# A mixture-of-experts, attention, mixture-of-experts kernel: weights sent by SyncE, pads and transposes in stages, a fifth split buffer, a new plan

**Profiler page.** The page is one execution under the profiler, slowest core; times in us unless marked ns, Lnnn a source line. Parts: engine busy times, 40 slices in busy tenths (PEclk is TensorE's granted clock), DMA queues, the critical chain, the costliest instruction groups (busy, mean ns, idle before and its releaser), DMA issues.

```text
span 922.0 us, 17647 instructions
## 1 busy us (share of the span) xinstructions
PE 726.3 (79%) x4673; PEld 433.7 (47%) x4673; DVE 580.3 (63%) x1655; ACT 516.3 (56%) x957; POOL 350.1 (38%) x372
## 2 busy tenths in 40 slices
PE   1652647997889897899888988789987789889972
PEld 0551324554445553555555555455544445545542
DVE  4578955432377785787878788787558233345554
ACT  2757732332549784888788786778653233333330
POOL 2376780000341166255462736251503000175533
PEclk9975678999999999999999999999999899999996
DMA  9941255555795487778697878876886665699996
GB/s 341 415 127 57 86 148 144 121 115 114 148 180 111 89 177 167 132 142 186 130 190 131 188 133 179 136 160 129 151 157 165 126 112 120 130 210 208 198 207 196
DMA packets 321833, 146.50 MB, mean 159 GB/s; under 512 B 289616, under 2 KB 310736, under 8 KB 320976
## 3 DMA queue, kind: packets, MB, share of 16 engines
q1 hardware_dynamic: 308592, 99.22, 54.5%
q0 software_dynamic: 12288, 33.57, 13.6%
q10 hardware_dynamic: 864, 12.58, 3.3%
HBM read 33.89 MB, written 41.94 MB: 82 GB/s over the span
## 4 chain that ended last, share of the span: by engine, by line
SPq 27%; DMA 20%; PE 19%; DVE 12%; issue 8%; ACT 8%; POOL 5%; ACTq 0%; POOLq 0%; DVEq 0%
PE B L1125 10%; SPq L986 8%; SPq L1003 6%; DMA t_gh<-t_gp 6%; PE B L1137 5%; SPq L979 5%; DMA t_hta<-t_s 4%; SPq L1011 3%; POOL hs L915 3%; DMA t_W<-t_W 3%; DMA t_ph<-t_s 3%; DMA t_ph<-t_p 2%; DVE t_th L1650 2%; PE B L1150 2%; ACT t_hp L1225 1%
## 5 line engine op out<-in xcount | busy, mean ns | idle before, releaser
L1125 PE MATMUL B<-t_W,t_ht 128*128 x1704 | 406.4, 385 | 36.5 <-DMA t_ht<-hs 17.5
L1125 PEld LDWEIGHTS B<-t_W,t_ht 128*128 128x128 f16 x1704 | 167.8, 99 | 217.2 <-issue 62.6
L1650 DVE SCALAR_TENSOR_TENSOR t_th<-B,t_K,t_th 128x512 f32<-128x512 f32 x142 | 105.9, 747 | 123.8 <-PE B L1125 111.5
L1137 PE MATMUL B<-t_W,t_gh 128*128 x1140 | 144.6, 277 | 33.0 <-DMA t_gh<-t_gp 28.6
L915 POOL DMA_INDIRECT hs<-t_s,t_POS x112 | 122.7, 1095 | 94.3 <-DVE t_POS L1553 65.5
L936 POOL DMA_INDIRECT t_hp<-ys,t_POSY x64 | 63.2, 987 | 246.8 <-DMA ys<-t_W 199.2
L1137 PEld LDWEIGHTS B<-t_W,t_gh 128*128 128x128 f16 x1140 | 109.4, 99 | 71.7 <-issue 46.9
L1256 ACT ACTIVATE t_th<-B,t_K 128x512 f32<-128x512 f32 x142 | 96.8, 683 | 72.1 <-PE B L1125 66.0
L1272 ACT ACTIVATE t_W<-B 128x256 f32<-128x256 f32 x142 | 52.8, 375 | 102.9 <-PE B L1137 99.0
L1265 ACT ACTIVATE t_gp<-t_th 128x512 f16<-128x512 f32 x95 | 59.2, 623 | 75.8 <-DVE t_th L1650 56.7
L1656 DVE TENSOR_TENSOR t_gp<-t_th,t_gp 128x512 f16<-128x512 f32 x95 | 67.4, 709 | 46.3 <-ACT t_gp L1265 46.1
(11 more groups left out here) (196 smaller groups left out, 906.4 us busy)
## 6 DMA issues: line engine op xcount, KB each, us to landing
ys<-t_W SPq DMA_DIRECT2D x142, 128.0 KB
t_W<-wk ACTq DMA_DIRECT2D x6, 2048.0 KB, 20.1
t_X<-x SPq DMA_DIRECT2D x8, 512.0 KB, 8.0
out<-t_X SPq DMA_DIRECT2D x7, 512.0 KB, 4.2
hs<-t_ph SPq DMA_DIRECT2D x18, 128.0 KB, 1.7
t_ht<-hs SPq DMA_TRANSPOSE x142
hs<-t_s,t_POS POOLq DMA_INDIRECT x112
t_gh<-t_gp SPq DMA_TRANSPOSE x95, 3.3
```

Of the source, the lines that this page charges most:

```text
L1125: t = eng.matmul(B[b][:], HT[n % 3][:, (2 * hl + db) * 128:(2 * hl + db) * 128 + 128], W16[:, bass.ds(expert[n] * 4096 + (db * 2048 + wl * ...
L1137: t = eng.matmul(B[b][:, 0:256], GH[n % 3][:, gl, fb * 128:fb * 128 + 128], W16[:, bass.ds(expert[n] * 2048 + (W2OFF + wl * 1024 + fb * 25 ...
L1650: eng.scalar_tensor_tensor(out=th[:], in0=B[b1][:], scalar=K[:, 7:8], in1=th[:], op0=ALU.mult, op1=ALU.mult).then_inc(free[b1], 1)
```

**Starting point.**

| what | value |
|---|---|
| time, median of 3 runs (lowest, highest) | 918.8 us (913.73, 922.99) |
| the profiled execution, its span | 923.77 us, 922.0 us |
| TensorE (PE) busy | 726.3 us, 79% |
| VectorE busy | 580.3 us, 63% |
| ScalarE busy | 516.3 us, 56% |
| GpSimd busy | 350.1 us, 38% |
| up matmuls, L1125 | 406.4 us |
| down matmuls, L1137 | 144.6 + 72.4 us |
| chain that ended last | SyncE issues 27%, DMA 20%, PE 19%, DVE 12% |

**Computes.**

```python
# x: 8 x 512 x 256 float32, so 4096 tokens of 256
x = x + 0.5 * ffn(layernorm(x))      # layer 0
x = x + attention(layernorm(x))
x = x + 0.5 * ffn(layernorm(x))      # layer 1

def ffn(xf):                          # 8 experts, 512 hidden, top 2
    probs = softmax(xf @ gate_w.T)
    weights, idx = top_k(probs, 2); weights /= weights.sum(-1)
    x1 = silu(einsum('td,efd->tef', xf, w1))
    x3 = einsum('td,efd->tef', xf, w3)
    out_all = einsum('tef,edf->ted', x1 * x3, w2)
    return sum over the two experts of weights * out_all

def attention(x):                     # per block of 512 tokens
    A = adjacency of the 8 most similar earlier tokens (x @ x.T)
    score = where(A, (x @ W_q.T) @ (x @ W_k.T).T / sqrt(32), -1e9)
    msg = softmax(score) @ x
    return gelu((mix * x + (1 - mix) * msg) * gain + bias) * scale
```

**Modification.** SyncE issues the six weight transfers right behind x; before, ScalarE did so once the sixth part of x was there. The nine writes of zero rows (`pads`) are nine stages of the plan instead of one. The transpose of a block for attention (`ht`) is two stages, one for each half. The two float32 tiles `sim` become one, which before the attention serves as a fifth split buffer for the first norms; what used to lie in them at the start (`wqs`, `diag`) moves into `P16`. Layer 1's tables are computed after 16, 24 and 32 token tiles instead of 12, 20 and 32. The planner's durations, transfer loads and priorities are other numbers, and so is the order it makes; the score stage of a later first group waits for an earlier group's positions.

```diff
 PARTS = (((0, 8), (1, 8), (1, 12), (1, 16), (1, 20), (1, 24), (1, 28), (1, 32)),
-         ((0, 12), (0, 20), (1, 20), (1, 24), (1, 28), (1, 30), (1, 31), (1, 32)))
-KNOWN = ((8, 32), (12, 20, 32))
+         ((0, 16), (0, 24), (1, 24), (1, 28), (1, 30), (1, 31), (1, 32)))
+KNOWN = ((8, 32), (16, 24, 32))
...
-    "heads": ("DVE", 1.9, 0), "sum": ("PE", 0.9, 0), "scale": ("DVE", 3.5, 0), "wh": ("ACT", 1.06, 0),
+    "heads": ("DVE", 1.9, 0), "sum": ("PE", 0.65, 0), "scale": ("DVE", 3.5, 0), "wh": ("ACT", 1.06, 0),
...
-DMA = {"load": 0.8, "gt": 1.6, "turn": 1.6, "ht": 3.2, "pt": 0.4, "store": 0.35, "fetch": 0.85, "scatter": 0.85, "out": 0.35}
+DMA = {"load": 0.8, "gt": 1.6, "turn": 1.6, "ht": 1.6, "pads": 0.35, "pt": 0.4, "store": 0.35, "fetch": 1.1, "scatter": 1.0, "out": 0.35}
...
-TWO = 80
+TWO = 100
-SPREAD = 0
+SPREAD = 1
...
-    s16 = [Lease(i) for i in range(4)]
+    s16 = [Lease(i) for i in range(5)]
...
-                yield Want("pads", (L,), (("table", (L, k)),), gives=(of(("pz", L), ph),))
+                for i in range(9):
+                    yield Want("pads", (L, i), (("table", (L, k)),), gives=(of(("pz", L), ph),) if i == 8 else ())
...
-            yield from scores(2 * g + s, ("gb", 0, g) if s == 0 else None, o)
+            yield from scores(2 * g + s, ("gb", 0, g) if s == 0 else None, o, (("rpos", (0, g - 2)),) if g > 1 else ())
...
-        yield Want("ht", (b,), (("low", (8 + b, 1)), ("scatter", (0, 3, 7)), ("heads", ())),
+        yield Want("ht", (b, 0), (("low", (8 + b, 0)), ("scatter", (0, 3, 7)), ("heads", ())),
                    ((("hta", b), s16[3], ("att", b), 1),))
+        yield Want("ht", (b, 1), (("low", (8 + b, 1)),))
...
+            for i in range(6):
+                eng.dma_start(W[:, 4 * i + 2:4 * i + 6, :], wk_d[:, 4 * i:4 * i + 4, :]).then_inc(d_w[i], 16)
             eng.dma_start(lg[:], lg_d).then_inc(d_lg, 16)
             eng.dma_start(bias[:], bias_d).then_inc(d_bias, 16)
...
-                    eng.dma_start(hs_d[L][SPARE:SPARE + 128, :], zrow).then_inc(d_pad, 16)
-                    e.wait_ge(s_padi, L + 1)
-                    for i in range(8):
-                        row = eng.value_load(PADI[0:1, i:i + 1], min_val=0, max_val=SPARE - 128)
+                    if i == 0:
+                        eng.dma_start(hs_d[L][SPARE:SPARE + 128, :], zrow).then_inc(d_pad, 16)
+                    else:
+                        e.wait_ge(s_padi, L + 1)
+                        row = eng.value_load(PADI[0:1, i - 1:i], min_val=0, max_val=SPARE - 128)
                         eng.dma_start(hs_d[L][bass.ds(row, 128), :], zrow).then_inc(d_pad, 16)
...
-            e.wait_ge(d_x[5], 16)
-            for i in range(6):
-                eng.dma_start(W[:, 4 * i + 2:4 * i + 6, :], wk_d[:, 4 * i:4 * i + 4, :]).then_inc(d_w[i], 16)
```

More of the change, by code:

```diff
@@ L108 @@
     "stats": ("DVE", 0.72, 0), "aggr": ("DVE", 0.6, 0), "root": ("POOL", 1.1, 0), "shift": ("DVE", 0.1, 0),
-    "normal": ("ACT", 1.97, 0), "nhi": ("ACT", 1.23, 0), "low": ("DVE", 0.68, 0), "turn": ("SP", 1.25, 2.4),
-    "flip": ("PE", 0.55, 0), "flop": ("ACT", 1.05, 0),
+    "normal": ("ACT", 1.97, 0), "nhi": ("ACT", 1.23, 0), "low": ("DVE", 0.68, 0), "turn": ("SP", 1.25, 3.3),
+    "flip": ("PE", 0.8, 0), "flop": ("ACT", 1.05, 0),
     "score": ("PE", 0.25, 0), "rcopy": ("DVE", 0.25, 0), "rtop": ("DVE", 1.4, 0), "rsel": ("DVE", 1.75, 0),
@@ L113 @@
     "scatter": ("POOL", 2.35, 2.5), "count": ("PE", 0.2, 0), "table": ("DVE", 3.6, 0), "ypos": ("DVE", 4.8, 0),
-    "zero": ("POOL", 0.5, 0), "pads": ("SP", 9.0, 2.5), "load": ("SP", 1.25, 2.2), "which": ("PE", 0.05, 0), "up": ("PE", 1.3, 0),
+    "zero": ("POOL", 0.5, 0), "pads": ("SP", 0.95, 2.5), "load": ("SP", 1.22, 2.6), "which": ("PE", 0.05, 0), "up": ("PE", 1.3, 0),
     "tanh": ("ACT", 0.6, 0), "gate": ("DVE", 0.66, 0), "high": ("ACT", 0.53, 0), "glow": ("DVE", 0.61, 0),
-    "gt": ("SP", 1.27, 2.4), "down": ("PE", 1.32, 0), "evict": ("ACT", 0.27, 0), "store": ("SP", 0.6, 2.0),
-    "fetch": ("POOL", 2.3, 2.8), "join": ("DVE", 0.93, 0), "ht": ("SP", 1.4, 3.2), "qk": ("PE", 1.3, 0),
+    "gt": ("SP", 1.27, 2.8), "down": ("PE", 1.32, 0), "evict": ("ACT", 0.27, 0), "store": ("SP", 0.6, 2.0),
+    "fetch": ("POOL", 2.3, 2.8), "join": ("DVE", 0.93, 0), "ht": ("SP", 1.25, 3.3), "qk": ("PE", 1.3, 0),
     "qkout": ("ACT", 0.5, 0), "qklow": ("DVE", 0.65, 0), "sim": ("PE", 0.0, 0), "sco": ("PE", 0.0, 0),
     "top": ("DVE", 0.0, 0), "veil": ("ACT", 0.0, 0), "mask": ("DVE", 0.0, 0), "exp": ("ACT", 0.0, 0),
-    "mix": ("ACT", 0.4, 0), "phi": ("ACT", 0.0, 0), "plo": ("DVE", 0.0, 0), "pt": ("SP", 1.2, 2.4),
+    "mix": ("ACT", 0.4, 0), "phi": ("ACT", 0.0, 0), "plo": ("DVE", 0.0, 0), "pt": ("SP", 1.2, 2.9),
     "msg": ("PE", 0.0, 0), "blend": ("DVE", 0.4, 0), "affine": ("POOL", 1.6, 0), "gelu": ("ACT", 0.97, 0),
@@ new lines @@
+    "fetch": 0.53, "join": 0.9, "stats": 1, "aggr": 3.6, "root": -0.55, "shift": 1.54, "normal": -0.05, "nhi":
+    0.55, "low": 1.51, "ht": 1.37, "qk": 0.97, "qkout": 0.6, "qklow": 0.67, "sim": 0, "sco": -0.17, "top": 0.26,
+    "veil": 0.64, "mask": 2.86, "exp": 0.19, "mix": -0.37, "phi": 0.38, "plo": 1.66, "pt": 2.07, "msg": 0.24,
+    "blend": 0.99, "affine": -1.25, "gelu": 2, "resid": -0.06, "turn": 0.86, "score": -0.38, "rcopy": 0.48,
+    "rtop": 3.46, "rsel": 0.18, "rexp": 0.95, "rweight": -0.55, "rank": 0.94, "rpos": 1.33, "scatter": -0.37,
@@ L141 @@
+    "out": -1.5, "count": -0.06, "table": 2.19, "zero": 3.61, "pads": 0.36, "ypos": -0.85, "sum": -0.93,
+    "scale": -1.14, "small": 1.87, "heads": 0.38, "wh": 0.08, "wl": -0.17, "gain": 2.64, "mixed": -0.05,
+    "minus": 1, "expo": -0.55, "plus": 0.3, "loga": 1.11, "factors": 2, "load": 0.41, "which": -0.9, "up": 0.3,
+    "down": -0.73, "tanh": 0.12, "gate": 1.24, "high": -0.03, "glow": 2.4, "gt": 0.3, "evict": 0.1, "store":
+    0.66}
 EARLY = {
-    "stats": 0.6, "aggr": 0.87, "root": -0.4, "shift": 0.43, "normal": -0.89, "nhi": 1, "low": 0.81, "flip":
@@ L143 @@
-    -0.12, "flop": -0.16, "score": 0.74, "rcopy": 0.53, "rtop": 0.06, "rsel": 0.3, "rexp": -1.19, "rweight":
-    -0.09, "rank": 0.48, "rpos": 0, "scatter": -1.5}
+    "stats": 0.22, "aggr": 0, "root": 1, "shift": -0.14, "normal": 0.12, "nhi": 0.4, "low": 0.09, "flip": 0.43,
+    "flop": 0.17, "score": -0.63, "rcopy": 2, "rtop": -0.29, "rsel": -0.23, "rexp": 1.53, "rweight": -2.42,
+    "rank": 0.55, "rpos": 0.3, "scatter": -0.44}
 HEAD = {
-    "load": 0.34, "which": 0, "up": 0.38, "down": 0.16, "tanh": 0.7, "gate": 0.08, "high": 4.52, "glow": 0.6,
@@ L147 @@
-    "gt": 0, "evict": 4.53, "store": -0.61}
+    "load": -0.4, "which": 0.78, "up": 3.19, "down": 1.15, "tanh": 0, "gate": 0.42, "high": 3.87, "glow": 1.42,
+    "gt": 0.53, "evict": 0.56, "store": 0.23}
 TAIL = {
-    "fetch": -0, "join": -0.42, "load": 0.5, "which": 0.77, "up": 0, "down": 0, "tanh": 0, "gate": 1.81, "high":
-    3.34, "glow": 0.89, "gt": -0.14, "evict": -0.79, "store": 3}
+    "fetch": -1.43, "join": 0.25, "load": 0.22, "which": -0.77, "up": 0.38, "down": 0.16, "tanh": 0.38, "gate":
@@ L151 @@
+    2, "high": 3.06, "glow": 1, "gt": -0.65, "evict": 1, "store": -0.06}
 NORM = ("stats", "aggr", "root", "shift", "normal", "nhi", "low", "turn", "score", "flip", "flop")
@@ L311, in there @@
     def there(i):
-        return 4.5 + 1.6 * i
+        return 5.2 + 1.9 * i
     def sums():
         for k in range(24):
-            yield Want("sum", (k,), (21.5 + 6.0 * (k // 4),), chain=False)
+            yield Want("sum", (k,), (21.0 + 6.2 * (k // 4),), chain=False)
     def scales():
@@ L357, in norm, with scores @@
         yield Want("low", (n, 1), gives=() if 8 <= n < 16 else (of(("hp", n), hp),))
-    def scores(n, gb, o):
+    def scores(n, gb, o, before=()):
         P.streams.append(turns(n))
         for h in range(2):
-            yield Want("score", (n, h), (("small", ()), ("flop" if n < 8 else "turn", (n, h))), takes=((gb, bank[o], n, 1),) if gb and h == 0 else (),
+            yield Want("score", (n, h), (("small", ()), ("flop" if n < 8 else "turn", (n, h))) + before, takes=((gb, bank[o], n, 1),) if gb and h == 0 else (),
                        gives=(of(("gt", n, h), ph),))
@@ L448, in attend @@
     def attend(b):
-        yield Want("ht", (b,), (("low", (8 + b, 1)), ("scatter", (0, 3, 7)), ("heads", ())),
+        yield Want("ht", (b, 0), (("low", (8 + b, 0)), ("scatter", (0, 3, 7)), ("heads", ())),
                    ((("hta", b), s16[3], ("att", b), 1),))
+        yield Want("ht", (b, 1), (("low", (8 + b, 1)),))
         for m in range(2):
-            yield Want("qk", (b, m), (("ht", (b,)),) + (() if b == 0 else (("sco", (b - 1, 3)),)),
+            yield Want("qk", (b, m), (("ht", (b, 1)),) + (() if b == 0 else (("sco", (b - 1, 3)),)),
                        ((("qk", b, m), work, ("qk", b, m), 1),))
@@ L469, in sims_of @@
         for i in range(4):
-            yield Want("sim", (b, i), (("ht", (b,)),), ((("bs", b, i), bank[5], 0, 1),), us=0.06 + 0.325 * (i + 1))
```

(37 more changed lines are left out.)

**Predicted.** The prediction took TensorE to bound the kernel for most of its length, from 160 to 860 us. Its terms summed to 13 to 18 us, about 15 off 918.8: 904 us, range 889 to 921 us.

**Effect.** Run time went up by 2.2%.

The changed kernel takes 939.46 us (median of 10 runs, 934.78 to 943.79) against 919.62 us (913.16 to 924.66) for the kernel before on the same chip; the ratio is 1.0224, with a 95% interval of 1.0188 to 1.026. The forecast of 904 us, faster by over 1%, missed by 35 us and on the wrong side.

What follows compares the result with a forecast made beforehand.

Steps and rivals of the forecast that it cites:

- the later tables and the spread of the final gathers: Layer 1's tile counts known later (16 and 24) and final gathers spread over the tiles: a gain of 1 to 2 us.
- The rival named: SyncE's eight added issues, loads behind in attention, second-layer tiles starting later: start's gain lost, 930 us; slower by over 1%: 0.11.
- The start: Kernel start: SyncE sending weights takes 3.7 us off the chain, fifth split buffer frees first norms; 3 to 4 us for both.
- The pads: Layer 1, from 705.81 us: pad writes cut into stages let a transpose slip in between, against a 6.9 us wait; 5 to 6 us.
- layer 0's pads: Layer 0's 9.2 us stall: also waits for scatters and the last pad, which the cut does not spare; 1 to 2 us.
- Attention in halves: Attention blocks, 11.6 us of TensorE waits: the first half's transpose can go earlier; 3 to 4 us back, against eight more SyncE issues.

**Why the prediction was wrong.**

**Main cause.** The tables of layer 1 at 16, 24 and 32 token tiles instead of 12, 20 and 32 cost more than everything else of the change brings: put alone into the kernel before, they took it from 918.16 us to 946.73 us (ratio 1.0327, 1.0253 to 1.0402), and the whole change took it to 939.46 us (ratio 1.0224). What the runs explain of it lies at the far end of the layer. A gather of a token tile may start only when every expert tile that can hold its rows is stored, and without a whole table at 20 the first 20 token tiles wait for expert tile 54 instead of 46. In the changed kernel layer 1's first gather started at 848.8 us instead of 801.7 us (843.4 us in the kernel before with only the gathers delayed). GpSimd needs 64 gathers at 1.25 us or a little more each; it made them with less than 1 us of waits, the last at 931.1 us, so the start of the first one set the end. In the kernel before it had 3 left when the last tile was stored, and 19 with only the gathers delayed. That delay alone took the kernel to 938.88 us (ratio 1.0142, 1.0062 to 1.0222), though TensorE's last tile began at 907.4 us as before (906.5 us). Leaving out 16 gathers at the end of that run brought it to 924.36 us (ratio 1.005).

**The step that failed.** The prediction put the later tables and the spread of the final gathers down as a gain of 1 to 2 us. It is a loss of 28.6 us for the tables, by medians, put alone into the kernel before. The spread changes nothing: the planner makes the same order with it at 0. The prediction read TensorE at four fifths busy as the bound all the way to the end and did not look at what has to follow the last tile. The gate of a gather stands in the function that gives the last tile, not in the diff's own lines. The page before had it too: GpSimd waited 199.2 us for stores and was then busy 39.11 us of the 60 us up to 860 us, with 23.05 us more behind.

**The rival named took another path.** The prediction feared that the larger first table would let layer 1's tiles start late and that SyncE's added issues would hold loads back. A later start is there: with the tables alone layer 1's first up tile begins at 540 us instead of 513 us, and TensorE is busy for 79.43 us instead of 86.17 us between 500 and 600 us. In the profiled execution it was made up for, as the last down tile began at 906.1 us against 906.5 us. The tables alone cost 28.6 us and the late gathers alone 20.7 us by medians, 3.3% and 1.4% by ratios. What lies between them, 8 us by medians and 17 us by ratios, is not placed, so a part for the later start is not excluded. Added issues are not the cause: with all the new transfers and the old order the kernel took 916.25 us (ratio 0.9983, 0.9947 to 1.0019).

**The start.** The prediction put 3 to 4 us down for it. ScalarE's waiting and issuing, 3.7 us, was expected to leave the chain, and did: the first norm began at 11.30 us instead of 17.05 us, the scatters 7.2 us earlier. The step from there to the end failed. SyncE waits, in its order, for the last split of the weights, which began at 123.5 us in both, so the first transpose of a gate product was issued at 124.83 us and 124.82 us. Under the old order the same transfers brought that issue to 116.86 us, so it is the new order that held the splits back. The changed kernel's trace has a hole in the splits between 101 and 111 us, in which VectorE waits 4.74 us for TensorE; that this is the whole reason is argued and not tried.

**The pads.** The prediction expected 5 to 6 us from cutting layer 1's pad writes into stages, so that a transpose slips in between. That was right as a local reading and wrong for the end. TensorE's wait of 6.9 us is gone, and the stretch from 77% to 80% of the matmul work, in which the pad writes stood, took 21.2 us instead of 31.9 us. But six of the nine pad writes now come behind it, the last at 760.15 us, and the stretch up to 85% of the work took 54.9 us instead of 47.5 us. With the pads put back together in the changed kernel these two stretches took 29.4 us and 46.6 us instead of 21.2 us and 54.9 us, nearly the same sum, and the kernel took 935.63 us, no more than with them cut (ratios 1.019 and 1.0224, intervals that overlap). The cut moved the stall and did not take it away. The 1 to 2 us for layer 0's pads did not come either: TensorE's wait of 9.2 us there is one of 14.0 us in the changed kernel.

**Attention in halves.** TensorE's waits for the transpose of each attention block fell from 11.6 us to 9.4 us, 2 us where 3 to 4 us were put down. With all the new transfers in the old order no gain in the time could be told.

**What the rest of the change brings.** The whole change took 939.46 us, the tables alone 946.73 us: by medians the other parts win back about 7 us. The changed kernel with the old tables, which would show their worth directly, was not run. In the traces GpSimd waits 0.6 us for joins during its gathers instead of 7.5 us with the tables alone, but starts them at 848.8 us instead of 843.7 us, and the last one starts at 931.1 us in both. With 16 gathers left out at the end the changed kernel took 929.8 us: about 10 us of its loss go with the backlog, and about 12 us remain, in which the end waits for the later last tile instead. That tile's down matmul began at 909.1 to 918.7 us in four traces with the new order, and at 903.2 to 907.4 us in four with the old order and the old transfers. The lag is there ahead of layer 1's pads: at 77% of the matmul work the four with the new order stood at 698 to 708 us, the four with the old one at 693 to 703 us. So the attention stage seems slower in the new order, but single executions of one order lie some 10 us apart, and what in the order would do it stays open.

The end of an indirect transfer on GpSimd's row is not its landing: in the kernel with late gathers the last one began at 932.92 us and its row is 0.95 us long, but the chain of waits puts 2.84 us from that start to the moment when VectorE could go on:

```profile
932.92 2.84 DMA t_s<-ys,t_POSY
```

By that the trace agrees with the Trainium skill, "Perfetto Trace Analysis", DMA Instruction — SWDGE (GPSIMD), by which the recorded end is that of the descriptors' making and not of the data's move.

**What to carry to other kernels.**

When a change makes a gate coarser (a table computed less often, a wait for a later tile), follow it to the last consumer and count what the engine there has still to do when the producer ends; here 19 gathers left instead of 3 put the last one 20 us later. An engine that is idle for more than half of the span can still set the end, if its work may only begin late. An order tuned for one set of tables or durations has to be judged together with them, and when a stall is cut into pieces, the time has to be read behind the last piece: here 8 us were saved at the first pads and given back at the others.

**What the runs showed of the hardware.**

The granted clock of TensorE fell to its lower level of 1.2 GHz three times between 200 us and 700 us in the profiled execution of the kernel before (10 us in all), and nine times in that of the changed one (34 us), some of them behind nearly unbroken matmuls (at 638.4 us no gap in the 11 us before was over 0.4 us), others behind a pause, such as the 3.73 us that ended at 235.2 us. The means over the span were 0.943 and 0.928. Executions of one order differ here too: in two others with the order of the kernel before up to 800 us the clock fell seven times and twice. Why is open. In the tail of the kernel with late gathers a run of indirect gathers of 128 rows of 1 KB took 0.95 us for most, up to 1.17 us, with 0.30 us between, also behind TensorE's last matmul.
